# Graph-attention merge, layer normalization and gate product as one stage, with self-loop logits computed one stage earlier

## The chip, the cores and the metric

The kernel runs on one core of a Trainium2 chip. The metric is the device time of one execution in microseconds (us), lower is better. Before the change it is 4644.37 us, the median of three runs (4642.67 to 4645.29). The engines are called PE (TensorE, matrix products), DVE (VectorE), ACT (ScalarE), POOL (GpSimd) and SP (SyncE, which only issues DMAs here).

## The reference, cut to what matters

The program is a four-layer block over N = 6250 nodes with F = 256 features: graph attention, a mixture of experts, a graph maximum, a second mixture of experts, each behind a layer normalization and added to x. The change touches the end of the attention and the start of the first mixture:

```python
def _L0_gnn_ref(x, edge_index, W_l, b_l, W_r, b_r, att, bias):
    x_l = (x @ W_l + b_l).reshape(N, H, C)          # H = 4 heads, C = 64
    x_r = (x @ W_r + b_r).reshape(N, H, C)
    loop = jnp.arange(N)                            # one self-loop per node
    src = jnp.concatenate([edge_index[0], loop])    # 100000 edges sorted by dst
    dst = jnp.concatenate([edge_index[1], loop])
    e = jax.nn.leaky_relu(x_l[src] + x_r[dst], 0.2)
    logits = jnp.einsum('ehc,hc->eh', e, att)
    m = jax.ops.segment_max(logits, dst)
    a = jnp.exp(logits - m[dst])
    alpha = a / jax.ops.segment_sum(a, dst)[dst]
    return jax.ops.segment_sum(alpha[:, :, None] * x_l[src], dst) + bias
...
x = x + _L0_gnn_ref(_layernorm(x), edge_index, ...)
x = x + _L0_ffn_ref(_layernorm(x)[None], ...)[0]    # gates = softmax(xn @ gW + gb), top 2 of 4
```

## The kernel before, in words

The nodes lie in NT = 49 tiles of P = 128 nodes, in NG = 7 groups of TU = 7 tiles. The program is a row of blocks; a block ends on all engines before the next begins. Within a block each engine has a queue of its own and semaphores set the order between them; that order is written out by hand. There is no planner.

- *Projection* (lines 516 to 691) normalizes x, makes the rows x_l (with the linear part 0.2 att.x_l in four further columns, XW = 260) and x_r, and stores them as `xl_tab` and `xr_tab` in device memory. `bias_lr` holds b_l and b_r and is added at L678. DVE begins with `stats(0)`.
- *Softmax over edges* (lines 694 to 997) works by steps of 128 edges and stores, for each step and node, a partial sum of weighted rows, the sum of weights and the maximum: rows of SW = 264 columns in `soft_tab`. What crosses an edge tile is settled by the next stage.
- *Carry stage* (lines 1000 to 1102). POOL gathers the last rows of the edge tiles (L1035). PE turns their maxima (L1046), DVE copies them (L1093), runs two scans (L1095, L1096) and a subtraction, ACT takes the exponential, PE turns it back, DVE weights the rows (L1101), PE sums them in 98 matmuls (L1058), ACT copies each of seven results (L1070) and SP stores `soft_carry`. Beside it SP loads X (6.25 MB), the residual stream, which then stays in SBUF.
- *Merge stage* (lines 1105 to 1239), a loop over the seven groups. SP loads the group's own rows of both tables (`ol`, `orr`, L1138). POOL gathers for each tile the end row of its nodes from `soft_tab` (`ge`) and from `soft_carry` (`gc`), 14 gathers a group (L1152), two buffers each. DVE makes the self-loop logit: sum (L1191), times att (L1205), reduction (L1207), plus the linear part (L1208); ACT does the relu between (L1173). Then come small steps on 28 columns (L1211 to L1224) around an exponential on ACT (L1177), the weighting of the three parts (L1227, 128x1792 each), the sum of the parts on PE by 24 matmuls with the identity (L1164), and the addition to X (L1235). The attention bias is added to X at L1230. The sum on PE of group g starts only when DVE is done with X of group g - 1 (`s_mfree`).
- *Gate stage*, `gated("gate0", ...)` through `norm_phase` (lines 377 to 514): all 49 statistics on DVE (L413), one variance step for all tiles (L417 to L429, root on ACT), then for each tile normalize (L434), two transposes on PE (L493), two copies on ACT (`xts` L470 and the kept `XT` L472), the product with the gate weights, four columns wide (L508), and the bias addition (L1280). SP loads the mixture's weights beside it.
- The mixture follows at line 1329 and reads `gate`, `XT` and X.

Of the kernel before, what the change touches and what calls it, by code (L numbers as in the profile page):

```python
# [26 lines left out]
P = 128  # L27
# [17 lines left out]
TU = 7  # L45
# [39 lines left out]
def graph_block_kernel(nc, a, out):  # L85
    ctx = ExitStack()
    with ctx:
# [58 lines left out]
        def alone(eng):  # L146

            eng.sem_inc(settle, 1)
# [20 lines left out]
        src_s, dl_s = sb("src_s", [P, NS]), sb("dl_s", [P, NS])  # L169
        node_of = sb("node_tile_of_step", [1, NS], I32)  # L170
# [5 lines left out]
        xrc, xc = ExitStack(), ExitStack()  # L176
        xr_hi, xr_lo = sb("xr_hi", [P, NT, F], F32R, c=xrc), sb("xr_lo", [P, NT, F], F32R, c=xrc)
        xg = sb("xg", [P, 3, TU, F], c=xc)
        w_lr = sb("w_lr", [P, KF, 2 * F], c=xc)
        bias_lr = sb("bias_lr", [P, 2, F], c=xc)  # L180

# [17 lines left out]
        with ExitStack() as c:  # L199
# [22 lines left out]
            def _(sp):  # L222
# [15 lines left out]
                load(sp, bias_lr[:, 1, :], row(a["L0_gnn_b_r"], F))  # L238
                load(sp, att_b[:, :], row(a["L0_gnn_att"].rearrange("h c -> (h c)"), F))
# [292 lines left out]
        with ExitStack() as c:  # L532
# [86 lines left out]
            def _(dve):  # L619
# [380 lines left out]
        X = sb("X", [P, NT, F])  # L1000
        s_tail, s_cg, s_lr, s_cpn, s_cm, s_ct, s_ce, s_cx, s_cb, s_cw, s_cs, s_cr = (sem(n) for n in (
            "x_tail_cleared", "run_rows_landed", "run_dst_broadcast", "run_masks_ready", "run_maxima_turned", "run_top_step",
            "run_exponents_ready", "run_exp_ready", "run_weights_turned_back", "run_rows_weighted", "run_sum_ready", "run_sum_copied"))
        nc.clear_and_free_semaphores(soft_sems)
        with ExitStack() as c:
            rw = sb("run_rows", [NQ, KQ, SW], c=c)
            lr = sb("last_dst_of_tiles", [P, NE_T], c=c)
            lo = sb("last_dst_in_order", [H, NE_T], c=c)
            cpen = sb("run_penalty", [H, NE_T + 1], c=c)
            mo, mf, mt = (sb(n, [H, NE_T], c=c) for n in ("run_max", "run_running", "run_top"))  # L1010
            we, wx = sb("run_ex_in", [H, NE_T], c=c), sb("run_ex_out", [H, NE_T], c=c)
            same = sb("same_run", [NQ, KQ, NE_T], c=c)
            crow = sb("crow", [NQ, KQ, SW], c=c)
# [1428 lines left out]
```

## Time and profile before

| what | us |
|---|---|
| median of three runs | 4644.37 |
| the profiled execution | 4646.41 |
| its span in the trace | 4644.8 |
| PE busy | 3043.4 |
| DVE busy | 2845.7 |
| POOL busy | 2344.8 |
| ACT busy | 1423.9 |

The span runs from the first to the last instruction of the trace; the execution's own time has a little around it. Busy times of different engines overlap. The page's shares are averages over all stages, and the change touches a stretch of about 330 of 4645 us, so the views that count are those of that stretch. Times in the trace are counted from the span's start. PEclk is the TensorE clock that was granted, as a share of 2.4 GHz.

### The profile page before, as it was taken

How to read it: one execution, taken by the hardware profiler on the slowest of the kernel's cores; microseconds unless marked ns; L12 is line 12 of the kernel's file. 1: busy time of each engine (PE TensorE's matmuls, PEld its weight loads, DVE VectorE, ACT ScalarE, POOL GpSimd, SP SyncE). 2: the span in 40 equal slices, each digit the busy share in tenths (PEclk: the TensorE clock that was granted, in tenths of full speed). 3: DMA queues.
4: the chain of work that ended last, by engine and by line, in shares of the span. 5: the costliest groups of instructions: out<-in, count | busy, mean ns of one | idle time of the engine just before them, and what ended most of it. 6: DMA issues, size and time to landing. Idle time of an engine off the chain costs nothing. (4 is left out here: it accounts for less than half of the span.)

```text
span 4644.8 us, 68383 instructions
## 1 busy us (share of the span) xinstructions
PE 3043.4 (66%) x14965; PEld 2162.0 (47%) x14966; DVE 2845.7 (61%) x4909; ACT 1423.9 (31%) x3833; POOL 2344.8 (50%) x2672
## 2 busy tenths in 40 slices
PE   4789999999994468996000000000758889999988
PEld 2345555555552255554000000000636569999976
DVE  5879999999983753226344444443234338888842
ACT  1523333333330032222000000000243138888841
POOL 1377777777753700000677777776710543333354
PEclk9989999999996758998555555555866999999999
DMA  4767777777764500001566666665403148788853
GB/s 126 253 184 221 225 221 221 225 221 222 224 194 146 158 20 0 0 0 48 174 208 209 207 206 210 208 207 187 119 20 149 66 137 238 237 237 237 237 159 104
DMA packets 542423, 774.29 MB, mean 167 GB/s; under 512 B 66644, under 2 KB 439661, under 8 KB 542363
## 3 DMA queue, kind: packets, MB, share of 16 engines
q1 hardware_dynamic: 437003, 472.20, 31.6%
q0 software_dynamic: 105360, 301.40, 22.3%
q8 instruction: 24, 0.39, 0.0%
q14 instruction: 36, 0.29, 0.0%
HBM read 486.33 MB, written 287.05 MB: 167 GB/s over the span
## 5 line engine op out<-in xcount | busy, mean ns | idle before, releaser
L829 POOL DMA_INDIRECT xl<-xl_tab,gather_index x832 | 836.2, 1005 | 300.4 <-issue 196.3
L1563 POOL DMA_INDIRECT mb<-xp_tab,max_gather_index x784 | 750.5, 957 | 240.5 <-issue 221.1
L1606 PE MATMUL ft<-ident,last_max 128*128 128x128 f32 x2 | 0.7, 432 | 1006.1 <-PEq L1532 1006.1
L799 PE MATMUL segment_sum<-xl,same 128*128 128x260 f32 x1664 | 479.6, 412 | 53.7 <-ACT state L861 41.9
L1606 PEld LDWEIGHTS ft<-ident,last_max 128*128 128x128 f32 x2 | 0.3, 202 | 1006.5 <-issue 1006.5
L768 PE MATMUL zp<-xl,ident 128*128 128x512 f32 x832 | 439.7, 610 | 18.2 <-DVE q L915 10.3
L2221 PE MATMUL eh<-xt,ew_split 128*128 128x256 f32 x2736 | 397.9, 281 | 8.3 <-DVE xt L2297 8.3
L2335 POOL CAST ew_split<-ew_raw 128x256 fp32r<-128x256 f32 x458 | 211.7, 463 | 374.3 <-DVE ew_split L2293 225.3
L2206 PE MATMUL ey<-ew_split,eh_split 128*128 128x256 f32 x2736 | 395.0, 280 | 0.2 <-DVE eh_split L2311 0.2
L771 PE MATMUL zp<-xr_hi,onehot 128*128 x832 | 385.0, 485 | 0.0
L1585 DVE SCALAR_TENSOR_TENSOR mb<-mb,keep 128x256 f32<-128x256 f32 x672 | 326.5, 486 | 90.2
L866 ACT ACTIVATE state<-segment_sum 128x260 f32<-128x260 f32 x832 | 322.4, 388 | 193.1 <-PE segment_sum L799 172.1
L799 PEld LDWEIGHTS segment_sum<-xl,same 128*128 128x128 f32 x1664 | 259.2, 190 | 259.7 <-ACT state L866 141.0
L2221 PEld LDWEIGHTS eh<-xt,ew_split 128*128 128x128 f32 x2736 | 352.1, 189 | 8.7 <-DVE xt L2297 8.7
L2206 PEld LDWEIGHTS ey<-ew_split,eh_split 128*128 128x128 f32 x2736 | 352.9, 188 | 0.3 <-issue 0.3
L2293 DVE TENSOR_TENSOR ew_split<-ew_raw,ew_split 128x512 fp32r<-128x512 f32 x458 | 322.6, 705 | 10.7 <-POOL ew_split L2335 10.7
L1739 ACT ACTIVATE wlr_t<-ltb 128x512 f32<-128x512 f32 x2 | 1.1, 594 | 1018.2 <-PE ltb L1701 1018.2
L1578 DVE COPY max_gather_index<-src_i 128x7 int32 x112 | 19.6, 175 | 473.4 <-DMA mb<-xp_tab,max_gather_index 473.4
L2311 DVE TENSOR_TENSOR eh_split<-eh_full,eh_split 128x256 fp32r<-128x256 f32 x456 | 245.3, 538 | 79.0 <-ACT eh_split L2276 77.0
L915 DVE SCALAR_TENSOR_TENSOR q<-zp,att 128x1024 f32<-128x1024 f32 x208 | 244.1, 1214 | 8.2 <-issue 7.8
L1555 POOL MEMSET zero_row<- 1x512 f32 x1 | 0.5, 514 | 483.7 <-POOLq L384 483.7
L919 DVE TENSOR_REDUCE lgr<-q 128x32 f32<-128x2048 f32 x104 | 237.8, 2286 | 3.6
(435 smaller groups left out, 6453.4 us busy)
## 6 DMA issues: line engine op xcount, KB each, us to landing
soft_tab<-state SPq DMA_DIRECT2D x208, 528.0 KB
max_tab<-mb SPq DMA_DIRECT2D x112, 896.0 KB
ew_raw<-in_L_ffn_W1p SPq DMA_DIRECT2D x228, 256.0 KB, 4.9
ew_raw<-in_L_ffn_W2p SPq DMA_DIRECT2D x114, 256.0 KB, 5.0
ew_raw<-in_L_ffn_W2p SPq DMA_DIRECT2D x57, 512.0 KB, 6.3
dlb<-dl_tab SPq DMA_DIRECT2D x104, 256.0 KB, 4.4
slot_x<-slot_zeros SPq DMA_DIRECT2D x19, 768.0 KB, 19.9
xs<-slot_x SPq DMA_DIRECT2D x57, 256.0 KB, 3.9
```

What stands on the lines that cost most here:

```text
L768: nc.tensor.matmul(zp[h][:, t:t + 2, :], ident[:, :], xl[:, k, h * HS + t:h * HS + t + 2, 0:F], start=True, stop=False)
L771: nc.tensor.matmul(zp[h][:, t + d:t + d + 1, :], onehot[:, h, t + d, :], xr_hi[:, bass.ds(n, 1), :], start=False, stop=False)
L799: nc.tensor.matmul(ob[t % 2][:, 0:XW], same[:, t, :], xl[:, k, t, :], start=True, stop=True).then_inc(s_o, 1)
L829: pool.indirect_dma_start(xl[:, k, t, :], None, xl_tab, bass.IndirectOffsetOnAxis(ix[:, k, t:t + 1], 0)).then_inc(s_row[k][t // HS], 16)
L866: nc.scalar.activation(state[:, t // HS, t % HS, 0:XW], ob[t % 2][:, 0:XW], ACT.Copy).then_inc(s_evo, 1)
L915: nc.vector.scalar_tensor_tensor(out=q[:, h * HS:(h + 1) * HS, :], in0=zp[h][:, :, :], scalar=0.0, in1=att8[:, :].unsqueeze(1).broadcast_t ...
L1563: pool.indirect_dma_start(mb[:, b, t, :], None, xp_tab, bass.IndirectOffsetOnAxis(ix[:, b, t:t + 1], 0)).then_inc(s_mrow[b], 16)
L1585: nc.vector.scalar_tensor_tensor(out=mb[:, k, t, :], in0=prev, scalar=keep[:, bass.ds(e, 1)], in1=mb[:, k, t, :], op0=ALU.mult, op1=ALU.ma ...
L2206: m = nc.tensor.matmul(yp[b][:, j, :], hs[:, q % RW, h_, j * P:(j + 1) * P], ws[:, slot, w_, F:2 * F], start=(q == 0 and j == 0 and i == 0 ...
L2221: m = nc.tensor.matmul(hp[f % 2][:, 0:ST], ws[:, f % RW, w_, k * P:(k + 1) * P], xt[:, b, x_, k, :], start=(k == 0 and i == 0), stop=(k == ...
L2293: nc.vector.tensor_tensor(ws[:, f % RW, LO, :], wr[:, b, f, :], ws[:, f % RW, HI, :].bitcast(F32), ALU.subtract).then_inc(s_wlo, 1)
L2311: nc.vector.tensor_tensor(hs[:, f % RW, LO, :], hf[:, f % 2, :], hs[:, f % RW, HI, :].bitcast(F32), ALU.subtract).then_inc(s_hlo, 1)
```

## The change

The merge stage and the gate stage become one block, and part of the merge moves forward:

- *Projection*: SP loads the attention bias in the preparation stage. DVE adds it to b_l and subtracts it from b_r before `stats(0)`. Since the weights of a node sum to one, the bias then comes out with the weighted rows; x_l + x_r is as before. The additions to X (L1230) go.
- *Carry stage*: SP loads own rows of groups 0 and 1 of both tables ahead of X, of group 2 behind X, and of groups 3 to 6 behind the store of `soft_carry`, each once the logits of two groups before are done. POOL, after the row gathers and the memset, issues the seven end-row gathers of groups 0, 1 and 2, and adds x_l to x_r for each of the seven groups. DVE makes the logits (relu and att in one instruction, reduction, small sum): group 0 before its wait for the run maxima, groups 1 to 6 after the weighting L1101, and waits for the last. Large temporaries of the stage lie in the space of `XT`.
- *New stage*: `ge` has three buffers, `gc` and `ol` two. SP loads `ol` again. POOL gathers `gc` of two groups, then per group `gc` two ahead and `ge` three ahead. Everything is unrolled. PE: the sums of group g + 1, then transposes and gate products of group g. The product reads `XT`, so ACT copies a tile once. Statistics, variance and normalization go by groups of seven tiles, with four buffers for the normalized tile.
- `src_s`, `dl_s` and `node_of` are freed with `xr_hi` after the softmax stage. The functions `group_loop`, `gated` and `norm_phase` stay for later stages.

```diff
@@ preparation and projection
+                load(sp, gat_bias[:, :], row(a["L0_gnn_bias"], F))
...
+                dve.wait_ge(loaded, total["loaded"])
+                for s, op in enumerate((ALU.add, ALU.subtract)):
+                    v(nc.vector.tensor_tensor(bias_lr[:, s, :], bias_lr[:, s, :], gat_bias[:, :], op))
                 stats(0)
@@ carry stage, SP
+                def own_rows(g):
+                    w = slice(g * TU, (g + 1) * TU)
+                    if g >= 2:
+                        sp.wait_ge(s_sl, g - 1)
+                    sp.dma_start(ol[:, g % 2], own_l[:, w, :]).then_inc(s_ol[g % 2], 16)
+                    sp.dma_start(orr[:, g % 2], own_r[:, w, :]).then_inc(s_or[g % 2], 16)
+                own_rows(0)
+                own_rows(1)
                 load(sp, X[:, 0:NT - 1, :], a["x"][0:(NT - 1) * P, :].rearrange("(t p) f -> p t f", p=P))
                 sp.wait_ge(s_tail, 1)
                 load(sp, X[0:TAIL, NT - 1, :], a["x"][(NT - 1) * P:N, :])
+                for g in range(2, SELF_FIRST + 2):
+                    own_rows(g)
                 sp.wait_ge(s_cr, KQ + 1)
                 store(sp, soft_carry[0:NE_T, :].rearrange("(q k) f -> q k f", k=KQ), crow[:, :, :])
+                for g in range(SELF_FIRST + 2, NG):
+                    own_rows(g)
@@ carry stage, POOL
                 nc.gpsimd.memset(X[:, NT - 1, :], 0.0).then_inc(s_tail, 1)
+                for g in range(NG):
+                    if g < NM:
+                        end_rows(pool, g)
+                    pool.wait_ge(s_ol[g % 2], 16 * (g // 2 + 1))
+                    pool.wait_ge(s_or[g % 2], 16 * (g // 2 + 1))
+                    nc.gpsimd.tensor_tensor(orr[:, g % 2], orr[:, g % 2], ol[:, g % 2, :, 0:F], ALU.add).then_inc(s_sz, 1)
@@ carry stage, DVE
+                v(nc.vector.tensor_scalar(att8[:, :], att_b[:, :], 1.0 - SLOPE, None, ALU.mult))
+                def self_logits(g):
+                    b, w = g % 2, slice(g * TU, (g + 1) * TU)
+                    dve.wait_ge(s_sz, g + 1)
+                    nc.vector.scalar_tensor_tensor(out=orr[:, b], in0=orr[:, b], scalar=0.0,
+                                                   in1=att8[:, :].unsqueeze(1).broadcast_to([P, TU, F]),
+                                                   op0=ALU.max, op1=ALU.mult).then_inc(s_sq, 1)
+                    dve.wait_ge(s_sq, g + 1)
+                    step(nc.vector.tensor_reduce(self_l[:, w, :], orr[:, b].rearrange("p t (h c) -> p t h c", h=H), AX.X, ALU.add))
+                    nc.vector.tensor_tensor(self_l[:, w, :], self_l[:, w, :], ol[:, b, :, F:XW], ALU.add).then_inc(s_sl, 1)
...
+                for g in range(SELF_FIRST):      # SELF_FIRST = 1
+                    self_logits(g)
                 dve.wait_ge(s_cm, 1)
...
+                for g in range(SELF_FIRST, NG):
+                    self_logits(g)
+                dve.wait_ge(s_sl, NG)
@@ new stage, SP and POOL
+                own_rows(0)                      # ol alone; from g = 2 behind s_msum >= g - 1
+                own_rows(1)
+                load(sp, wg[:, :, :], a["L0_ffn_gW"].rearrange("(k p) n -> p k n", p=P))
+                load(sp, gb[:, :], row(a["L0_ffn_gb"], 4))
+                total["gate0"] = total["loaded"]
+                for g in range(2, NG):
+                    own_rows(g)
+                sp_more(sp)
...
+                run_rows(0)                      # seven gathers of gc each
+                run_rows(1)
+                pool_more(pool)
+                for g in range(NG):
+                    if g + 2 < NG:
+                        pool.wait_ge(s_msum, g + 1)
+                        alone(pool)
+                        run_rows(g + 2)
+                    if g + NM < NG:              # NM = 3
+                        end_rows(pool, g + NM)
@@ new stage, PE
+                def total_(g):
+                    if g:
+                        pe.wait_ge(s_xadd, g)
+                    for n, x in enumerate((ge[:, g % NM], gc[:, g % 2], ol[:, g % 2])):
+                        pe.wait_ge(s_mw, g * 3 + n + 1)
+                        for w in pairs:
+                            m = nc.tensor.matmul(sump[:, w, :], ident[:, :], x[:, w, 0:F], start=(n == 0), stop=(n == 2))
+                    m.then_inc(s_msum, 1)
+                def gates(g):
+                    for t in range(g * TU, (g + 1) * TU):
+                        turn(t)
+                        if t:
+                            product(t - 1)
+                total_(0)
+                pe.wait_ge(loaded, total["gate0"])
+                for g in range(1, NG):
+                    total_(g)
+                    gates(g - 1)
+                gates(NG - 1)
+                product(NT - 1)
@@ new stage, ACT
+                exp(0)
+                for g in range(1, NG):
+                    exp(g)
+                    rest(g - 1)                  # root of the variance, then seven copies to XT
+                rest(NG - 1)
@@ new stage, DVE
+                def added(g):
+                    w = slice(g * TU, (g + 1) * TU)
+                    dve.wait_ge(s_msum, g + 1)
+                    nc.vector.tensor_tensor(X[:, w, :], X[:, w, :], sump[:, :, :], ALU.add).then_inc(s_xadd, 1)
+                    dve.wait_ge(s_xadd, g + 1)
+                    for t in range(g * TU, (g + 1) * TU):
+                        v(nc.vector.bn_stats(st6[:, t, :], X[:, t, :]))
...
+                def normalize(g):
+                    w = slice(g * TU, (g + 1) * TU)
+                    dve.wait_ge(s_gd, g + 1)
+                    step(nc.vector.reciprocal(rstd[:, w], tmp[:, w]))
+                    for t in range(g * TU, (g + 1) * TU):
+                        if t >= 4:
+                            dve.wait_ge(s_gt, t - 3)
+                        nc.vector.tensor_scalar(xn[:, t % 4, :], X[:, t, :], mean[:, t:t + 1], rstd[:, t:t + 1],
+                                                ALU.subtract, ALU.mult).then_inc(s_gn, 1)
+                        if t >= 3:
+                            take(t - 3)          # waits for product(t - 3), adds the gate bias
+                exponents(0)
+                weights(0)
+                for g in range(NG):
+                    if g + 1 < NG:
+                        exponents(g + 1)
+                    added(g)
+                    if g + 1 < NG:
+                        weights(g + 1)
+                    variance(g)
+                    normalize(g)
```

## Rows read from the trace of the kernel before

**Rows 1.** Busy time by stage: carry, merge, gate (start:end and length in us).
```profile
core 0: us, PE busy (x) PEld busy (x) DVE busy (x) ACT busy (x) POOL busy (x), PEclk, DMA share, GB/s
1405.00:1467.00 62.00, 30.31 (x133) 23.98 (x133) 16.39 (x22) 3.76 (x9) 7.70 (x8) 0.70 0.45 139
1467.00:1653.00 186.00, 82.05 (x168) 37.85 (x168) 127.50 (x140) 13.78 (x14) 128.94 (x112) 0.69 0.51 141
1653.00:1736.00 83.00, 61.21 (x295) 57.99 (x295) 46.09 (x157) 33.23 (x101) 0.71 (x3) 0.51 0.07 19
```

**Rows 2.** Timeline of the carry stage: start us, us, engine, line, out<-in, [idle before <-releaser].
```profile
1416.42 0.92 POOL L1035 DMA_INDIRECT run_rows<-soft_tab,last_row  x1 [0.30 <-issue]
1417.34 0.64 POOL L1037 MEMSET X<- 128x256 f32 x1
...
1424.08 1.54 DVE L1093 COPY run_max<-tm 4x448 f32<-4x448 f32 x2 [5.15 <-PE tm L1046]
...
1432.97 2.02 DVE L1101 TENSOR_TENSOR run_rows<-run_rows,run_back 112x1792 f32<-112x1792 f32 x1
...
1458.97 0.39 ACT L1070 ACTIVATE crow<-run_sum 112x260 f32<-112x260 f32 x1 [2.68 <-PE run_sum L1058]
```

**Rows 3.** Timeline of the merge stage's start and first group.
```profile
1467.44 0.40 SPq L1138 DMA_DIRECT2D ol<-xl_tab  x1
1468.68 1.00 POOL L1152 DMA_INDIRECT ge<-soft_tab,ie  x1 [0.83 <-POOL ic L1147]
...
1475.44 2.03 DVE L1191 TENSOR_TENSOR orr<-orr,ol 128x1792 f32<-128x1792 f32 x1 [40.45 <-DMA orr<-xr_tab]
...
1487.38 0.94 POOL L1152 DMA_INDIRECT gc<-soft_carry,ic  x1 [0.30 <-issue]
...
1490.83 0.19 DVE L1211 TENSOR_TENSOR mtop<-ge,gc 128x28 f32<-128x28 f32 x1 [7.30 <-DMA gc<-soft_carry,ic]
...
1493.56 2.03 DVE L1227 TENSOR_TENSOR ge<-ge,wexp 128x1792 f32<-128x1792 f32 x1
...
1497.44 2.02 DVE L1227 TENSOR_TENSOR ol<-ol,wexp 128x1792 f32<-128x1792 f32 x1
...
1504.35 3.17 PE L1164 MATMUL merge_sum<-ol,ident 128*128 128x512 f32 x8
...
1507.56 2.02 DVE L1235 TENSOR_TENSOR X<-X,merge_sum 128x1792 f32 x1 [4.01 <-PE merge_sum L1164]
```

**Rows 4.** Groups of instructions by line in the merge stage (busy us, mean ns).
```profile
L1207 DVE TENSOR_REDUCE self_l<-orr 128x28 f32<-128x1792 f32 x7 | 14.1, 2020 | 0.2
```

**Rows 5.** Timeline of the gate stage, and its table load among the groups by line.
```profile
1654.45 15.78 DVE L413 BATCH_NORM_STATS2 st6gate<-X  x48 [0.20 <-issue]
...
1670.26 0.24 DVE L417 TENSOR_TENSOR meangate<-st6gate 128x49 f32<-128x49 f32 x1
...
1672.44 1.06 DVE L434 TENSOR_SCALAR xngate<-X,meangate,rstdgate 128x256 f32<-128x256 f32 x3
...
1734.69 0.16 DVE L1280 TENSOR_TENSOR gate<-mm_ps0gate,gate_gb 128x4 f32<-128x4 f32 x1 [0.69 <-PE mm_ps0gate L508]
...
L461 ACT ACT_TABLE_LOAD x1 | 1.3, 1283 | 18.3 <-PEq L1121 18.3
```

**Rows 6.** One line of the projection stage (duration ns min/median/max, first and last start).
```profile
L656 DVE TENSOR_TENSOR xr_lo<-proj_row,xr_hi x49: 414/416/418, 97.4 to 226.8; 128x256 fp32r<-128x256 f32 x49
```

**Rows 7.** POOL and DVE beside each other: two lines of the last expert stage, one gather.
```profile
L2335 POOL CAST ew_split<-ew_raw x458: 386/401/857, 3795.2 to 4459.4; 128x256 fp32r<-128x256 f32 x153
...
L2311 DVE TENSOR_TENSOR eh_split<-eh_full,eh_split x456: 407/556/641, 3801.5 to 4462.3; 128x256 fp32r<-128x256 f32 x152
...
1496.71 1.63 POOL L1152 DMA_INDIRECT gc<-soft_carry,ic  x1 [0.30 <-issue]
```

**Rows 8.** Busy time by 2 us around the second group's sums in the merge stage.
```profile
1522.00:1524.00 2.00, 2.00 (x3) 0.67 (x2) 2.00 (x2) 0.00 (x0) 1.69 (x2) 0.50 0.37 76
...
1532.00:1534.00 2.00, 0.00 (x0) 0.00 (x0) 1.98 (x1) 0.00 (x0) 1.59 (x2) 1.00 0.51 91
1534.00:1536.00 2.00, 0.00 (x0) 0.00 (x0) 1.37 (x1) 0.00 (x0) 1.17 (x4) 0.75 0.50 93
```

More of the change, by code:

```diff
@@ L180, in graph_block_kernel @@
         bias_lr = sb("bias_lr", [P, 2, F], c=xc)
+        gat_bias = sb("gat_bias", [P, F], c=xc)
         def load_x(sp, g):
@@ new lines, in graph_block_kernel, with part, end_rows @@
+        ol = sb("ol", [P, 2, TU, XW], c=mc)
+        self_l = sb("self_l", [P, NT, H], c=mc)
+        xt_flat = XT[:, :, :].rearrange("p k n -> p (k n)")
+        cut = [0]
+        def part(rows_, *shape):
+            n = int(np.prod(shape))
+            v_ = xt_flat[0:rows_, cut[0]:cut[0] + n]
+            cut[0] += n
+            return v_ if len(shape) == 1 else v_.rearrange("q (k n) -> q k n", k=shape[0])
+        def end_rows(pool, g):
+            for j in range(TU):
+                t = g * TU + j
+                pool.indirect_dma_start(ge[:, g % NM, j, :], None, soft_tab,
+                                        bass.IndirectOffsetOnAxis(idx_end[:, t:t + 1], 0)).then_inc(s_ge[g % NM], 16)
@@ L1165, in trip, with turn, product @@
                     m.then_inc(s_msum, 1)
-                group_loop(pe, trip)
+                def turn(t):
+                    pe.wait_ge(s_gn, t + 1)
+                    if t >= 2:
+                        pe.wait_ge(s_ge_t, t - 1)
+                    for k in range(KF):
+                        m = nc.tensor.transpose(xt_ps[t % 2][:, k * P:(k + 1) * P], xn[:, t % 4, k * P:(k + 1) * P], ident[:, :])
+                    m.then_inc(s_gt, 1)
+                def product(t):
+                    pe.wait_ge(s_ge_t, t + 1)
+                    if t >= 2:
+                        pe.wait_ge(s_gu, t - 1)
+                    for k in range(KF):
+                        m = nc.tensor.matmul(mm_ps[t % 2][:, 0:4], XT[:, k, t * P:(t + 1) * P], wg[:, k, :],
+                                             start=(k == 0), stop=(k == KF - 1))
+                    m.then_inc(s_gm, 1)
@@ new lines, in take @@
+                def take(t):
+                    dve.wait_ge(s_gm, t + 1)
+                    nc.vector.tensor_tensor(gate[:, t, 0:4], mm_ps[t % 2][:, 0:4], gb[:, :], ALU.add).then_inc(s_gu, 1)
+                def normalize(g):
+                    w = slice(g * TU, (g + 1) * TU)
+                    dve.wait_ge(s_gd, g + 1)
+                    step(nc.vector.reciprocal(rstd[:, w], tmp[:, w]))
+                    for t in range(g * TU, (g + 1) * TU):
+                        if t >= 4:
[4 more added lines that the diff above has]
+                            take(t - 3)
@@ new lines, in _ @@
+                dve.wait_ge(loaded, total["gate0"])
+                exponents(0)
[8 more added lines that the diff above has]
+                    normalize(g)
+                for t in range(NT - 3, NT):
+                    take(t)
+                dve.wait_ge(s_gu, NT)
@@ L1245, in top_two @@
+                v.wait()
+                total["v"] = v.n
+        mc.close()
         def top_two(step, pr, eq, sels, vals, r0, kk, rank, ne):
```

233 lines of the change are left out of this document (108 added, 125 removed).

## The prediction

> **What bounds the kernel now.** The edits touch one stretch of the program, so I read the busy times by stage first [rows 1]: the carry stage (62 us), the merge stage (186 us) and the gate stage (83 us). In none of them does one engine work all the time: in the merge stage DVE is busy 127.5 of 186 us, in the gate stage 46.1 of 83 and PE 61.2. They are chains, so the timeline decides, not the sums.
>
> In the carry stage [rows 2] the chain is: the last row gather issued at 1416.42, the maxima copied at 1424.08, the rows weighted at 1432.97, 98 matmuls, the last copy at 1458.97, the store.
>
> The merge stage takes 186/7 = 26.6 us a group, its start-up included. Its start [rows 3]: first gather at 1468.68, fourteen of them by 1488.3, `mtop` at 1490.83. Then, in the group, the three weightings run from 1493.56 to 1499.46 and PE ends its sums at 1507.5, 8.1 us after DVE had weighted the last part; DVE adds them to X at 1507.56. DVE meanwhile adds the bias and does `self_z`, and after the sum the self-loop product and the reduction for the next group, 2.02 us each [rows 4]. So the self-loop logits and the bias are five full passes over 1792 columns a group, four on DVE and one on ACT; two of the four hide PE's tail.
>
> The gate stage begins with 49 statistics in a row (16 us), then nearly 2.2 us of variance steps, then 49 tiles in 62.3 us, from 1672.44 to 1734.69, 1.27 us each [rows 5]; PE runs there at a granted clock of 0.51 [rows 1], the lower level, 1.2 GHz, and is the bound.
>
> **The change, part by part.** I work the times on the axis of the profile.
>
> *Projection stage.* Two 256-column sums stand on DVE before the first statistics, 0.41 us each, issued some 0.35 us apart [rows 6]: +0.7 us. The wait for `loaded` is one that PE has there already, and the added load on SP is one of eleven ahead of a long stage: nothing.
>
> *Carry stage.* SP issues four own-row loads before the X load, 3.7 MB. A pair lands 8.0 us after its issue (1467.44 to 1475.44) [rows 3], so group 0 is there at 1415, in time. POOL is what comes late. After its seven row gathers and the memset (1418.0) [rows 2] it issues seven gathers of group 0, at 0.95 + 0.30 = 1.25 us each: 8.8 us, until 1426.8. Only then comes its sum over 128x1792. The trace has no two-input sum on POOL. Bounds: a copy of 256 columns there takes 0.386 us at best [rows 7], so 2.7 us for seven such with one input, and 5.4 if the second input costs as much again. I take 4.0, the middle: 1430.8. The page "GPSIMD Engine Reference" of the Trainium skill (section on elementwise cycle accounting) gives 4497 ns for such an add over 2048 columns, an estimate of 3.9 us for 1792; the sum by it would be the same within half a microsecond.
>
> DVE has `self_logits(0)` placed ahead of its wait for the maxima: product 2.02, reduction 2.02 (as L1207) and a small sum, 4.3 us, until 1435.1. The copy of the maxima, which ran at 1424.08, starts 11.0 us later, and the whole chain with it. That is a wait added to the stage's own chain: behind it on DVE stand the scans and the weighting, and PE's 98 matmuls, ACT's copies and the store wait for these.
>
> POOL's second sum then falls at 1439.6 to 1443.6, after its seven gathers of group 1, on DVE's scans and subtraction (1436.7 to 1441.3 by the shift), which read two tensors of SBUF. A DVE sum with two such inputs that takes 0.407 us alone takes 0.556 in the median beside POOL's copies, and a POOL gather goes from 0.95 to 1.63 us beside DVE's weightings [rows 7]. Between 0 and 4 us, the length of the sum; I take 2. The last carry copy ends at 1459.4 + 13 = 1472.4.
>
> SP waits for that copy before it loads own rows 3 to 6. Pair 3 lands 8.0 us later, plus some 1.5 behind the carry store: 1482. Sum 4.0, logits 4.3: 1490.3. Pair 4 (5.4 us behind pair 3 in the queues) gives logits(4) at 1495.9; only that frees the buffer for pair 6: landed 1503.9, summed 1507.9, logits(6) 1512.2. The next block's first gather goes out at about 1513.1 (before: 1468.68). **Carry stage: +44.4 us.** None of it is hidden: the stage ends with these logits.
>
> *Merge and gate as one.* Start: seven gathers instead of fourteen, 8.8 us, and 2.5 until landed as for the last before `mtop` [rows 3]: first exponents at 1524.4, weighting from 1527.1 (2.7 later), to 1533.0, PE's sums done 8.1 later, 1541.1. X sum 2.0 and seven statistics at 0.33 [rows 5]: 1545.5. weights(1): small steps 1.4, weighting 5.9: W(1) = 1552.8.
>
> From there the period goes through PE, since total_(g+1) stands ahead of gates(g) in its queue. DVE finishes weights(g+1); PE needs 8.1 more. DVE's variance and first three normalizations (3 us) lie beside that, and its fourth waits for a product PE has not begun. Then PE turns four tiles and makes their products. At 1.2 GHz a tile is 1.27 us [rows 5], so four take 5.1 to 5.4; at 2.4 GHz I estimate 3.3, from halving the cold durations and leaving the copy between. The clock stays up about 3 us past the sums: it is 1.00 at 1532 to 1534 and 0.75 on average in the next 2 us, with PE idle [rows 8]. I take 4.5. Then DVE: exponents 1.0, X sum and statistics 4.4, small steps 1.4, weighting 5.9: 12.7. Period 8.1 + 4.5 + 12.7 = 25.3 us, where before a group cost 26.6 in merge and 83/7 = 11.9 in gate. The third gather buffer costs and buys nothing here: POOL needs at most 14 gathers a period, 17.5 to 21 us, and runs a group ahead. Own rows (one load, not two) are issued two groups ahead. ACT's exponential and root use different tables, 1.3 us a load [rows 5], twice a period; the loads lie beside DVE's added() and weights(), with about a microsecond to spare.
>
> W(6) = 1552.8 + 5 x 25.3 = 1679.3. PE's tail 8.1, four tiles 4.5, X sum and statistics 4.4, variance and root 1.9: 1698.2. The last group's seven tiles at 1.27 and 2.0 until the first is out: 1709.1, against 1734.85. **Merge and gate: 266.2 to 196.1, -70.1 us.** Sum: +0.7 + 44.4 - 70.1 = -25.0 us. The profiled execution took 4646.4 us (span 4644.8), so 4621.4; on the median of the runs, 4644.4, that is 4619.4.
>
> **Rivals.** *Faster, the clock.* PE's work per period goes from about 12 us in 26 to 18 in 25, so the sums may start at 2.4 GHz. Then PE ends 5.6 us after DVE, not 8.1 (three times 3.17, begun 3.9 before DVE ends) [rows 3], and four tiles take 3.3: 3.7 less in each of five periods, and some 10 less in the first and the last tail and the last seven tiles: -25 - 28 = -53, 4591. For it: the load. Against it: the gate stage keeps PE busy for 62 us and stays at 0.51 [rows 1].
>
> *Slower, the same clock the other way.* The small transposes and four-column products between the sums hold the clock at 1.2 GHz through the sums too. At 0.50 PE does 3 of these matmuls in 2 us [rows 8], and eight take 3.17 us at the higher level [rows 3]: twice as long, so 24 take 16 to 18 us, not the 12 of today: the tail becomes 14. Seven tails of +6 and gates at 5.4: +47 on the forecast, 4666. It decides once the tail is over 11.7 us (7 x 3.6 eats the 25). For it: 0.51 in the gate stage. Against it: the sums are as dense as today, and today the clock rises within 4 us of them after 12 us of idleness.
>
> *No change, the shared port.* By "SBUF — State Buffer" of the Trainium skill, section "Who interferes with whom", a DVE instruction with two SBUF inputs and a GpSimd instruction that reads SBUF exclude each other for the whole instruction. The trace agrees in direction [rows 7]. As a mechanism of this kernel: POOL's sum holds off the scans, and each DVE product holds off POOL's next sum, so that each of the seven logits costs up to 2 us more in a chain that nothing hides; with a sum of 5.4 us (+6) this is +6 + 2 x 5 = +16: 4635.
>
> *The change does less than it says.* If exp(g+1) waits for its table each time, +1.3 a period, +8: inside the forecast's range.
>
> **How the numbers follow.** A measurement of this kernel tells 0.2%, 9.3 us, from no change. Forecast 4619, own range 4605 to 4634: 0.50. Faster clock 4591: 0.17. Port 4635: 0.20, half of it within 0.2%. Slow clock 4666: 0.13. Faster 0.71, same 0.13, slower 0.16. The range 4590 to 4648 holds the first three and leaves the slow clock out.
>
> **What would show it.** Right: the copy of the run maxima 11 to 13 us later in its stage; the carry stage's last instruction a small DVE sum with the wait before it on own rows or on POOL; the new stage in periods of 25 us in which DVE waits for PE's product once a group, for some 9 us. Wrong: a POOL sum far from 4 us; a period under 22 or over 29; the granted clock at 0.5 through a whole `merge_sum`. If the self-loop logits end with the carry store, the +44 is wrong; if DVE is never idle between normalizations, the PE tail is.

## The result, and the profile after

The changed kernel takes 4611.74 us, the median of four runs (4610.37 to 4614.61); the kernel before took 4643.52 beside it (4641.05 to 4645.29). The ratio is 0.9933, its 95% interval 0.9916 to 0.9950: 31.8 us faster, where 25.0 were forecast (4619.4 us). The profiled execution has a span of 4612.9 us against 4644.8. Of the last two kernels below one execution each, of 7966.88 and 7085.45 us, is left out of every number, and so is the profile of the first of the two, which is of that execution.

In the table below "carry" runs from the first own-row or X load of the carry stage to the first gather of the stage behind it, and "merge and gate" from there to the first reduction over the gate values, in the profiled execution.

| kernel | carry | merge and gate | span | median |
|---|---|---|---|---|
| before | 61.5 | 266.8 | 4644.8 | 4643.52 |
| after | 108.0 | 191.7 | 4612.9 | 4611.74 |
| after, profiled again | 106.8 | 190.1 | 4612.9 | 4614.60 |

So the carry stage costs 46.5 us more, and the fused stage gives 75.1 back. The sum, -28.6, leaves some 3 us of the 31.9 outside; in the second execution it is -31.3, and nothing is left outside. Differences of 3 us between two executions of one kernel are thus the grain of this view. The part behind the stretch, which the experiments leave alone, takes 2904 to 2913 us in the profiled executions.

The busy times by stage, to be set beside [rows 1] (start:end and length, then busy us of each engine, granted clock, DMA share, GB/s), of the kernel after:

```profile
1405.00:1514.00 109.00, 30.93 (x133) 24.36 (x133) 49.38 (x44) 3.76 (x9) 61.19 (x36) 0.62 0.71 221
1514.00:1706.50 192.50, 124.89 (x463) 79.31 (x463) 116.55 (x309) 36.20 (x74) 82.76 (x79) 0.69 0.50 97
```

Before, merge and gate together had DVE busy for 173.6 us and PE for 143.3; now it is 116.6 and 124.9, in a stage 76 us shorter. No engine is full in it. The carry stage, which had DVE busy for 16.4 of 62 us, now has 49.4 of 109.

The timeline of the carry stage after, picked rows of DVE, POOL and SP (answers to [rows 2]; start us, us, engine, line, op, out<-in, [idle before <-releaser]):

```profile
1426.23 3.98 POOL L1117 TENSOR_TENSOR orr<-orr,ol 128x1792 f32<-128x1792 f32 x1
1430.24 2.03 DVE L1162 SCALAR_TENSOR_TENSOR orr<-orr,att_self 128x1792 f32<-128x1792 f32 x1 [11.83 <-POOL orr L1117]
1430.37 2.73 POOL L1061 DMA_INDIRECT ge<-soft_tab,idx_end  x1 [0.16 <-issue]
1434.46 1.53 DVE L1185 COPY run_max<-tm 4x448 f32<-4x448 f32 x2
1436.02 1.78 DVE L1187 TENSOR_TENSOR_SCAN run_running<-run_penalty,run_max 4x784 f32<-4x784 f32 x1
1441.64 3.98 POOL L1117 TENSOR_TENSOR orr<-orr,ol 128x1792 f32<-128x1792 f32 x1
1443.35 2.01 DVE L1193 TENSOR_TENSOR XT<-XT,run_back 112x1792 f32<-112x1792 f32 x1
...
1470.45 0.32 SPq L138 DMA_DIRECT2D soft_carry<-XT  x1
1481.94 3.95 POOL L1117 TENSOR_TENSOR orr<-orr,ol 128x1792 f32<-128x1792 f32 x1 [21.92 <-DMA orr<-xr_tab]
1487.00 4.78 POOL L1117 TENSOR_TENSOR orr<-orr,ol 128x1792 f32<-128x1792 f32 x1 [1.10 <-DMA orr<-xr_tab]
1490.04 1.77 DVE L1167 TENSOR_TENSOR self_l<-self_l,ol 128x28 f32<-128x28 f32 x1
1495.92 0.19 DVE L1167 TENSOR_TENSOR self_l<-self_l,ol 128x28 f32<-128x28 f32 x1
1499.35 3.95 POOL L1117 TENSOR_TENSOR orr<-orr,ol 128x1792 f32<-128x1792 f32 x1 [7.58 <-DMA orr<-xr_tab]
1504.84 4.34 POOL L1117 TENSOR_TENSOR orr<-orr,ol 128x1792 f32<-128x1792 f32 x1 [1.54 <-DMA orr<-xr_tab]
1507.45 1.78 DVE L1167 TENSOR_TENSOR self_l<-self_l,ol 128x28 f32<-128x28 f32 x1
1513.33 0.19 DVE L1167 TENSOR_TENSOR self_l<-self_l,ol 128x28 f32<-128x28 f32 x1
```

The first logits wait 11.83 us for POOL's sum, and the copy of the maxima stands behind them: 1434.46, before 1424.08. Behind the store nothing runs but own rows, sums and logits, for 43 us, in two rounds of two groups that each begin with a wait on a DMA (21.92 and 7.58 us). The small sum of 28 columns takes 0.19 us alone and 1.77 where POOL's sum runs: at 1490.04 it ends at 1491.8, as POOL's sum does (1487.00 + 4.78).

One group of the new stage, picked rows of DVE and PE (answers to [rows 3] and [rows 5]):

```profile
1576.67 2.02 DVE L1348 TENSOR_TENSOR ge<-ge,wexp 128x1792 f32<-128x1792 f32 x1
1578.84 5.97 PE L1268 MATMUL merge_sum<-ge,ident 128*128 128x512 f32 x8 [7.09 <-DVE ge L1348]
1580.55 2.02 DVE L1348 TENSOR_TENSOR ol<-ol,wexp 128x1792 f32<-128x1792 f32 x1
1584.65 3.17 PE L1268 MATMUL merge_sum<-gc,ident 128*128 128x512 f32 x8
1587.66 3.17 PE L1268 MATMUL merge_sum<-ol,ident 128*128 128x512 f32 x8
1591.43 0.16 DVE L1372 TENSOR_TENSOR gate<-mm_ps0gate,gbgate 128x4 f32<-128x4 f32 x1 [6.14 <-PE mm_ps0gate L1282]
1594.14 0.16 DVE L1372 TENSOR_TENSOR gate<-mm_ps0gate,gbgate 128x4 f32<-128x4 f32 x1
1595.09 2.01 DVE L1353 TENSOR_TENSOR X<-X,merge_sum 128x1792 f32<-128x1792 f32 x1
```

The same stretch by 2 us (columns as in the windows above; the clock is the third number from the end), answers to [rows 8]:

```profile
1582.00:1584.00 2.00, 2.00 (x3) 0.67 (x2) 1.66 (x9) 0.21 (x1) 1.70 (x2) 0.50 0.24 68
1584.00:1586.00 2.00, 2.00 (x7) 1.14 (x6) 1.25 (x6) 0.00 (x0) 1.58 (x2) 0.91 0.49 139
...
1590.00:1592.00 2.00, 2.00 (x16) 1.57 (x14) 0.52 (x2) 0.69 (x2) 0.38 (x1) 1.00 0.03 7
1592.00:1594.00 2.00, 2.00 (x21) 1.91 (x21) 1.48 (x6) 1.06 (x4) 1.51 (x2) 1.00 0.97 285
1594.00:1596.00 2.00, 2.00 (x13) 1.90 (x13) 1.76 (x8) 1.03 (x4) 1.58 (x2) 0.65 1.08 294
```

DVE ends weighting at 1582.6. But for the variance steps and three normalizations it then waits until 1591.43, 6.14 us of it in one piece, for the first gate product, which stands behind the sums on PE; the first eight matmuls of the sums run at the 1.2 GHz level. The tiles behind the sums then go at 0.68 us each (four from 1591.43 to 1594.14), at a granted clock of 1.00. The ends of the third weighting lie at 1538.2, 1558.2, 1582.6, 1606.7, 1630.8, 1654.7 and 1678.7: periods of 20.0, 24.4, 24.2, 24.0, 24.0 and 23.9 us.

### The profile page after: what moved, and what is told of

Its sections match the earlier page's. It is cut to its first block and busy times, and to the rows that moved or that the text cites. A ratio compares the mean times of both kernels' runs of the same rounds, so it can differ in the third digit from the quotient of the medians.

```text
span 4612.9 us, 67632 instructions
## 1 busy us (share of the span) xinstructions
PE 3020.8 (65%) x14965; PEld 2143.0 (46%) x14966; DVE 2826.9 (61%) x4946; ACT 1414.5 (31%) x3793; POOL 2361.5 (51%) x2665
```

## The experiments

**The bias alone.** Question: what do the seven bias additions (14 us of DVE) cost? Edit on the kernel before:

```diff
+                for s, op in enumerate((ALU.add, ALU.subtract)):   # ahead of stats(0)
+                    v(nc.vector.tensor_tensor(bias_lr[:, s, :], bias_lr[:, s, :], gat_bias[:, :], op))
...
-                    step(nc.vector.tensor_tensor(xg, xg, bias[:, :].unsqueeze(1).broadcast_to([P, TU, F]), ALU.add))
```

> One part of the change alone, on the kernel before: the bias is added to b_l and taken from b_r in the projection stage, and the seven additions of 1792 columns to X in the merge stage go. Theory: in the merge loop that addition (2.02 us) lies beside PE's sums, for which DVE then waits 3.5 to 4 us a group, so DVE only waits longer: 0 in the seven groups, +0.7 us from the two sums ahead of the first statistics, so 4644 within 2 us. Rival, that each pass on DVE counts: 7 x 2.02 = -14 us, 4630.

Measured: 4642.86 us (4636.32 to 4645.75), ratio 0.9982 (0.9973 to 0.9991). The kernel before took 4651.13 us (4644.90 to 4657.01) beside this run and the three that follow, 7.6 more than beside the changed kernel, so these four are read by their ratio to it. In the traces the stretch goes from 328.2 to 326.6 us (carry 59.4, merge and gate 267.2), the span from 4644.8 to 4643.0. The timed gap, 4 to 12 us, is larger than what the traces show, and what makes the rest is open. What they do show lies ahead of the loop: in the kernel before, DVE waits for the bias, loaded at 1464.15, before it frees the first buffers for SP and POOL, and the first gather goes out 9.3 us behind the carry store (1459.38 to 1468.68); without that load it is 6.3 (1459.79 to 1466.05). SP in the kernel before:

```profile
1459.38 0.33 SPq L138 DMA_DIRECT2D soft_carry<-crow  x1
1464.15 0.36 SPq L134 DMA_DIRECT2D gat_bias<-in_L_gnn_bias  x1
1467.44 0.40 SPq L1138 DMA_DIRECT2D ol<-xl_tab  x1
```

The loop itself did not move: from the first group's weighting to the last it takes 143.0 us before and 142.9 here. Who DVE waits for shows why (waited for, us in total, times, longest), first in the kernel before:

```profile
DVE X L1235 <- PE merge_sum L1164: 29.3, 7, 6.4
```

and in the kernel with the bias alone:

```profile
DVE X L1237 <- PE merge_sum L1167: 47.1, 7, 8.4
```

Seven additions of 2.02 us (14.1) went, and the wait for PE's sums grew by 17.8. The addition itself had been free, and the rival of -14 us is out; the load of its operand had not.

**The first logits later.** The two kernels ask what the 10.4 us in front of the maxima cost. Edit on the kernel after, in the first of them (the second line only in the second, which also loads own rows 2 and 3 ahead of the store):

```diff
-        SELF_FIRST = 1
+        SELF_FIRST = 0
...
-                for g in range(2, SELF_FIRST + 2):     # and range(SELF_FIRST + 2, NG) behind the store
+                for g in range(2, 4):                  # and range(4, NG)
```

> The changed kernel with self_logits(0) behind the weighting instead of ahead of the wait for the run maxima (SELF_FIRST = 0; own rows of group 2 are then loaded behind the carry store too). Theory: the copy of the run maxima comes 10.4 us earlier and the store with it (1460 instead of 1470.5), but the stage ends with the own-row rounds behind the store, and these now start from pair 2 instead of pair 3: rounds of pairs 2, 4, 6 instead of 3, 5 (6), so one more half round. End of stage at about 1509 instead of 1513.5: -4 to -5 us against the changed kernel, 4607. Rival, that the wait of the chain is what the stage costs: -10 to -11 us, 4601.

> The changed kernel with SELF_FIRST = 0 and with the own rows of groups 2 and 3 issued ahead of SP's wait for the carry copies. Theory (the end of the carry stage is the chain own rows, POOL sum, logits, buffer free, and SP's wait for the carry copies starts it late): the store goes out at about 1460, pairs 4 and 5 right behind it with their buffers already free, then one round for pair 6: the stage ends at about 1492 instead of 1513.5, -21 us, 4591. Rival, that it is bound by POOL's instructions (28 gathers at 1.25 and 7 sums at 4.0 = 63 us from 1408, so 1471 plus the last logits 4.3) would give the end at 1476, -37 us, 4575; the rival that only the early wait costs: -10, 4601.

Measured: 4621.70 us (4619.22 to 4623.35), ratio 0.9940 (0.9926 to 0.9954), carry 111.1; and 4611.38 (4605.23 to 4611.57), ratio 0.9911 (0.9897 to 0.9924), carry 98.9. The changed kernel has 0.9933: by the ratios the first is some 3 us slower and the second some 10 us faster, as the carry stages are (+3.1 and -9.1). The intervals overlap, so the differences are read from the traces. Both expectations missed; the second comes near its rival of -10. In both the store leaves 8 us earlier in its stage (55.3 and 55.5 us from the start, instead of 63.7). What the stage costs is a chain of rounds: two groups are loaded, summed and reduced, and only then are the buffers free. From the first sum of one round to that of the next it is 17.4 to 17.6 us (after the change 1481.94 to 1499.35; 19.7 in the round whose product is held, below), and a last round of one group is 5.9 us shorter than one of two. The first kernel starts its rounds 8.7 us earlier, but must load five groups behind the store and has three rounds for two: its last one begins 9.0 us later. In the second, groups 4 and 5 are ready to go behind the store, but their buffers are not free: the logits of groups 2 and 3 end only at 1474.1 and 1478.3, since POOL's sums for them begin at 1462.02, behind all 21 gathers of end rows. Its last round begins 3.1 us earlier than after the change and has one group for two: 9.0 us.

The second kernel's DVE and POOL also show the two engines excluding each other (picked rows):

```profile
1430.74 4.78 POOL L1117 TENSOR_TENSOR orr<-orr,ol 128x1792 f32<-128x1792 f32 x1
1431.80 4.54 DVE L1189 TENSOR_TENSOR XT<-run_max,run_top 4x784 f32<-4x784 f32 x1
...
1462.02 7.90 POOL L1117 TENSOR_TENSOR orr<-orr,ol 128x1792 f32<-128x1792 f32 x2
...
1466.05 5.77 DVE L1162 SCALAR_TENSOR_TENSOR orr<-orr,att_self 128x1792 f32<-128x1792 f32 x1 [10.10 <-POOL orr L1117]
```

The product, 2.02 us alone, starts after POOL's first sum and ends at 1471.82, 1.9 us behind POOL's second one (1469.92). The subtraction behind the scans, 0.96 us after the change, takes 4.54 here (4.54 in the first kernel too): POOL's second sum falls on the carry chain, as the prediction had feared for the changed kernel, and the store leaves 8 us earlier instead of 10.4.

**A warmer PE.** Six more matmuls of 512 columns ahead of each group's sums, so that the clock has risen before they begin:

```diff
                     if g:
                         pe.wait_ge(s_xadd, g)
+                        for w in WARM * [pairs[0]]:            # WARM = 6, result overwritten
+                            nc.tensor.matmul(sump[:, w, :], ident[:, :], X[:, 0:2, :], start=True, stop=True)
```

> The changed kernel with six additional matmuls of 512 columns on PE ahead of each group's sums (their result is overwritten by the sums), in the 7 us in which PE waits for the first weighting. Theory (each period goes through PE's sums, the first eight of which run at 1.2 GHz until the clock has risen): the granted clock is 1.0 when the sums start, they end 5.6 us after DVE's last weighting instead of 8.1, the period goes from 24.1 to 21.6: 6 x 2.5 = -15 us against the changed kernel, 4597. Rival, that the clock rises only with the sums or that DVE has no slack: 0, 4612; if the added matmuls hold up the sums, +5.

Measured: 4613.02 us (4610.58 to 4618.79), ratio 0.9925 (0.9911 to 0.9938), merge and gate 185.9 us, periods of 22.5, 23.7, 23.8, 22.2 and 23.0. PE in two groups:

```profile
1573.40 8.38 PE L1267 MATMUL merge_sum<-X,ident 128*128 128x512 f32 x12 [1.74 <-DVE X L1356]
1581.61 3.17 PE L1271 MATMUL merge_sum<-ge,ident 128*128 128x512 f32 x8
...
1597.12 8.46 PE L1267 MATMUL merge_sum<-X,ident 128*128 128x512 f32 x12 [1.70 <-DVE X L1356]
1605.42 3.17 PE L1271 MATMUL merge_sum<-ge,ident 128*128 128x512 f32 x8
```

The real sums now run at the upper level, as wanted, but the warming takes 8.4 us, mostly at the lower one, and holds them back: they start at 1605.42, 2.6 us behind DVE's first weighting (ended at 1602.82), so the tail behind the last weighting is 7.9 us for 8.1. In the periods of 22.5 and 22.2 the clock was still up for part of the warming, and it was short enough (7.08 us in the first). The stage gains 5.8 us of the 15 expected (4.2 against the changed kernel's second profile). The ratio, 0.9925 for 0.9933, would be 4 us, and its interval does not tell it from none. So the sums at the lower clock seem to be part of the period, but this is a poor way to get them back.

**Control, and the third gather buffer.** These two and the two kernels below were timed together:

```diff
-        NM = 3
+        NM = 2
```

> The changed kernel itself once more, as the reference for the three kernels beside it. Expected: 4612 us (4610 to 4616), 31 to 32 us below the kernel before. If it comes out more than 4 us from that, the other kernels are read against this run and not against the first one.

> The changed kernel with two buffers for the gathered end rows instead of three; nothing else changes. Theory: in the fused stage the group's period of about 24.0 us is set by VectorE (weightings, normalization) and by TensorE's sums and transposes between them; the seven gathers of a group and the large adds keep GpSimd busy some 17 to 21 us of it, and the rows have landed long before they are wanted, so the third buffer buys nothing: 4612 +-2 us, periods of 24.0 +-0.3. Rival: with two buffers the end-row gathers of group g + 2 can only start behind the sums of group g, so they land late and every period grows by 2 to 4 us: six periods, 12 to 24 us, 4624 to 4636; the trace would then show VectorE's exponents (line 1284 and after) idle on the queue of the end rows in each group.

Measured: 4614.60 us (4612.54 to 4618.95) and 4616.14 (4610.14 to 4616.84), ratios to before 0.9936 and 0.9935, both with the interval 0.9922 to 0.9949; merge and gate 190.1 and 190.0. The third buffer buys nothing: with two, POOL still stands idle for 4.27 us before the gathers of a group (4.3 to 4.5 with three), and DVE waits for no end row: its waits on gathers are 16.9 us in all, on `gc` and at the stage's start, as after (16.6).

**The logits inside the fused stage.** Groups 0 and 1 are done in the carry stage behind the weighting; groups 2 to 6 in the new stage, after the third normalized tile of two groups before, just where DVE waited. So group 0's logits no longer stand ahead of the run maxima either, and the new stage's first own rows are already there when it begins. Edit on the kernel after, cut:

```diff
@@ carry stage, DVE (POOL's sums and SP's own rows 2 to 6 go)
-                for g in range(SELF_FIRST, NG):
+                for g in range(2):
                     self_logits(dve, step, g)
@@ self_logits
+                own_landed(dve, g)
+                own_sum(g)                       # on DVE; on POOL in the second kernel
@@ new stage, SP (for g = 2 to 6)
+                    sp.wait_ge(s_sl, g - 1)
                     sp.dma_start(ol[:, g % 2], own_l[:, g * TU:(g + 1) * TU, :]).then_inc(s_ol[g % 2], 16)
+                    sp.dma_start(orr[:, g % 2], own_r[:, g * TU:(g + 1) * TU, :]).then_inc(s_or[g % 2], 16)
@@ new stage, DVE, normalize(g)
+                        if t == g * TU + 2 and g + 2 < NG:
+                            self_logits(dve, step, g + 2)
```

> The changed kernel, with the self-loop logits taken out of the carry stage for groups 2 to 6: only groups 0 and 1 are computed there (behind the weighting of the matmuls' rows), groups 2 to 6 inside the fused stage, on VectorE alone (sum 1.9, weighted ReLU 1.9, reduction 2 us), placed in the 6 to 7 us in which VectorE waits for TensorE's sums and gates of a group. Theory: the carry stage goes from 108.0 us back to 61 to 65 (the kernel before: 61.5; the two groups' logits fit beside the matmuls' last columns and the store), the first exponents follow the first gathers by some 11.2 us instead of 14.9, because no own rows are loaded beside them, and the period stays at 24.0 to 25.0 since 6 us of work fill a wait of 6 to 7. Sum: -43 to -47, -3.7, 0 to +6: 45 us below the changed kernel, 4567 (4560 to 4573). Rival A: VectorE's wait isn't free, since what ends it is the transposes and gates that go by turns with VectorE's own copies: the 6 us then add wholly, five times 6 = +30, 4597. Rival B: the carry stage's length isn't set by the logits but by the store and the landing of the rows: carry stays above 90 us, 4600 or more.

> The same placement of the self-loop logits as in the kernel beside it (groups 0 and 1 in the carry stage, 2 to 6 in the fused one), but the sum of own left and right rows is GpSimd's (3.98 us for a group) as in the changed kernel, not VectorE's (about 1.9). Theory (GpSimd has no room, and its sum holds up VectorE's short instructions of two operands): GpSimd's 17 to 21 us of a 24 us period become 21 to 25, and the short additions that fall beside its sum take 1.8 us instead of 0.2: +0.5 to +1.5 a period, 3 to 8 us above the kernel with the sum on VectorE, 4570 to 4575. Rival: VectorE is what bounds the period, so 1.9 us less of it a period gives the same or less time: 0 to -8 us against the kernel with the sum on VectorE.

Measured, sum on DVE: 4562.21 us (4559.79 to 4566.58), ratio 0.9824 (0.9810 to 0.9837), 52.4 below the changed kernel timed with it and 83 below the kernel before. Carry 56.9 us, merge and gate 188.3, periods of 24.3, 24.1, 24.0, 23.9, 23.9: the same periods with 6.2 us more of DVE's work in five of the groups. Its DVE:

```profile
1579.41 0.40 DVE L1391 TENSOR_SCALAR xngate<-X,meangate,rstdgate 128x256 f32<-128x256 f32 x1
1579.73 2.02 DVE L1067 TENSOR_TENSOR orr<-orr,ol 128x1792 f32<-128x1792 f32 x1
1581.79 2.03 DVE L1075 SCALAR_TENSOR_TENSOR orr<-orr,att_self 128x1792 f32<-128x1792 f32 x1
1583.85 2.02 DVE L1079 TENSOR_REDUCE self_l<-orr 128x28 f32<-128x1792 f32 x1
1585.90 0.22 DVE L1080 TENSOR_TENSOR self_l<-self_l,ol 128x28 f32<-128x28 f32 x1
1586.05 0.15 DVE L1383 TENSOR_TENSOR gate<-mm_ps0gate,gbgate 128x4 f32<-128x4 f32 x1
```

The wait is filled to the last tenth: the gate value follows the logits with no idle time in its row. The first exponents come 11.9 us after the stage's first gather (1464.33 to 1476.20) instead of 14.9 (1514.68 to 1529.61); no own rows are loaded beside those gathers. The theory held; it was too careful by 7 us, mainly in the carry stage, which ends sooner than before the change: behind the store the first gather goes out after 5.4 us (1458.92 to 1464.33) for 9.3 before, where it stood behind the load of the bias.

Measured, sum on POOL: 4578.97 us (4573.95 to 4580.59), 16.8 above its neighbour: carry 62.1, merge and gate 196.8, periods of 25.3, 30.6, 26.9, 25.5 and 21.5. The theory had the sign and 3 to 8 us. What it had too small is what POOL's sum holds up. In the carry stage it is again the subtraction, 4.54 us for 0.96. In the new stage it is not only the short instructions (picked rows):

```profile
1582.50 5.04 POOL L1067 TENSOR_TENSOR orr<-orr,ol 128x1792 f32<-128x1792 f32 x1
1583.63 5.79 DVE L1359 TENSOR_TENSOR gc<-gc,wexp 128x1792 f32<-128x1792 f32 x1
1587.69 2.57 POOL L1085 DMA_INDIRECT ge<-soft_tab,idx_end  x1 [0.15 <-issue]
```

A weighting of 2.02 us takes 5.79 beside it: it ends at 1589.42, 1.9 us behind POOL's sum (1587.54), as if it had begun only then; and the gather ends 0.84 us behind the weighting. Three groups have such a weighting, 3.8 us longer each. "SBUF — State Buffer" of the Trainium skill, section "Who interferes with whom", says that a DVE instruction with two SBUF inputs and a GpSimd one that reads SBUF exclude each other as wholes; these rows agree. So do POOL's sums of 4.78 and 4.34 us, after the change, which end 3.82 us behind the DVE product that ran when they were issued.

**Is DVE the bound now?** The kernel with the sum on DVE once more, and with the six warming matmuls.

> The kernel with the self-loop logits of groups 2 to 6 on VectorE inside the fused stage, once more, as the reference for the one beside it. Expected: 4562 us (4558 to 4567).

> The kernel with the self-loop logits inside the fused stage, and six 512-column matmuls more ahead of each group's sums on TensorE (their result is overwritten), so that its clock has risen when the sums begin. With the logits in the carry stage the same six matmuls gave 5.8 us over the fused stage (191.7 to 185.9 us) and single periods of 22.2 to 22.5. Theory: now VectorE is busy 45.5 of 48.0 us (1553 to 1601 us), that is 22.75 us of a 24.0 us period, so warmer sums can save at most the 1.2 us of idle and dependent gaps a period, and the six matmuls hold the sums up where they come late: 0 +-3 us against the kernel beside it, 4559 to 4565. Rival: TensorE's sums (8.9 us, the first at half clock: 5.7 us of 3.2) still end the wait, and VectorE's logits only look like a full load: -6 us as before, 4556, with periods of 22.5 to 23 us.

Measured: 4563.05 us (4554.13 to 4568.29) and 4560.86 us (4552.44 to 4562.51), five executions each, ratios 0.9816 (0.9804 to 0.9829) and 0.9813 (0.9800 to 0.9825): no difference. Two busy rows over two periods, first with the logits inside the stage (from the profile of the first such run, above), then with the warming too:

```profile
1553.00:1601.00 48.00, 34.59 (x134) 21.80 (x133) 45.49 (x98) 11.47 (x22) 28.17 (x25) 0.71 0.75 172
```

```profile
1553.00:1601.00 48.00, 43.81 (x158) 25.18 (x157) 45.59 (x97) 11.48 (x22) 29.45 (x26) 0.86 0.73 171
```

The clock is higher (0.86 for 0.71), the period the same: DVE is busy 45.5 of 48 us and bounds the stage, as the theory said. With the warming PE ends its sums 7.0 to 7.2 us behind the last weighting instead of 8.0, and the next group's exponents begin 4.1 to 4.5 us behind the sums instead of 3.4: what PE gives back, DVE's logits take. With the logits outside the stage that stretch stayed at 3.4 in both kernels, so until then PE's tail did bound it. The two are close: with the sum on DVE and no warming, the sums still end 8.0 us behind the last weighting, and the gate value follows the logits at once.

## Why the prediction was right, and where not

*The sum.* Forecast -25.0, measured -31.8. Of the 6.8 us between them, 2.9 lie in the two stages (-28.6 in the profile, forecast -25.7) and 3.9 outside, where +0.7 was forecast and -3.2 is left. The second profile of the same kernel has -0.5 there, so these 3.9 us are not explained and may be the grain of the view.

*Projection, +0.7.* Too small to be seen, and not tested by itself.

*POOL's sum, 4.0 us between 2.7 and 5.4.* It took 3.98. The wait in front of the maxima was 10.4 us for 11.0.

*Contention, +2 on the scans.* Wrong in place. The scans kept their 1.78 us: the gather behind POOL's sum took 2.73 us instead of 0.95, since DVE's first product ran beside it, and two others beside the scans took 1.41 and 1.51, so that POOL's second sum began at 1441.64 and not 1439.6, behind the scans and the subtraction. That is luck: in the three kernels where the sum came earlier, the subtraction took 4.54 us for 0.96. The store left at 1470.45, not 1472.4. The contention came later instead, as 1.6 us on a small sum in two of the rounds and as POOL sums of 4.78 and 4.34 us.

*Behind the store.* The last logits ended at 1513.5 (1512.2), the first gather went out at 1514.68 (1513.1). The chain of own rows, sum, logits, own rows was read right, round by round; but own rows landed 11.5 us behind the store and not 9.5, which hid that the store had left 2 us early. Carry: +46.5 for +44.4.

*Start of the new stage.* The mis-sized term. I took 2.5 us from the last gather of the group's first seven until it had landed, as before the change; it was 6.2 (2.5 before, by [rows 3]). SP issues two loads of own rows there, and the kernel that has none there had 3.1; it differs in more than that. W(0), the end of the first group's third weighting, came at 1538.2, forecast 1533.0; 1.6 us of the delay come from the carry stage.

*The period, 25.3 us.* It was 24.1. PE's tail was 8.2 (8.1). The four tiles and DVE's work behind them were 3.4 and 12.5 (4.5 and 12.7): the granted clock stayed at 1.00 through the four tiles, so that the lower of the two tile times I had weighed, not the middle, was the true one. Five periods gave 6 us back, a little more than the start had lost (5.3 at W(1)): W(6) at 1678.7, forecast 1679.3. That two errors of one size met is luck. The wait for PE's product was forecast at some 9 us; the longest idle piece was 6.1 to 7.0.

*The end.* From W(6) to the last gate value: 27.2 us for 29.8; the four tiles took 3.3 (4.5), variance and root 1.4 (1.9), the last tiles 1.17 each (1.27). The last gate value is there at 1705.8, forecast 1709.1. Merge and gate: -75.1 for -70.1.

*The rivals.* The faster clock did not come for the sums (first eight at 5.97 us, the lower level) and came for the tiles. The slower clock did not come: in each group it rose 5 to 6 us after the sums began. The shared port is real and was worth more per instruction than I gave it, but in the changed kernel the carry chain met it only in the two short sums. In the kernel with POOL's sums inside the stage it held up both stages; that kernel takes 16.8 us more than the one with the sums on DVE, 13.7 of them in the two stages. The table loads lay beside DVE, as said. The chance of "faster", 0.71, does not follow from its parts, which add up to 0.77 (0.50, 0.17 and half of 0.20).

*What the sum did not ask.* I priced the 44 us of logits in the carry stage as the cost of the fusion. They were not: the fused period has 6 to 7 us a group in which DVE waits, and the prediction itself named a wait there. With the logits of five groups kept inside, the change is worth 83 us; the way it places them gives back 52. No run has the fusion by itself: the kernel of 83 us also has the cheaper logits (relu and att in one instruction) and the bias in the projection. The bias addition, too, had covered a wait; taking it out is worth 2 us in the traces and 4 to 12 by the timing.

## What to carry to other kernels

Before work is moved out of a loop, look in the loop's timeline for what it hides behind: passes that fill a wait are free there, and moved out they cost their whole length, and the loads that they wait for too, where two buffers make rounds of them. A pass taken from an engine that then only waits longer is worth nothing: count the gap that remains. A full pass with two SBUF inputs is better kept on DVE than given to POOL where DVE has such passes of its own.

## What the runs showed of the hardware

- A 128x1792 sum of two inputs on POOL took 3.95 to 4.00 us alone, and 4.07 to 5.04 where DVE's passes with two SBUF inputs ran when it was issued; on DVE it takes 2.02.
- A DVE instruction with two SBUF inputs beside it ended only with it or after it: 0.19 became 1.77, 0.96 became 4.54, 2.02 became 5.79. A reduction, with one input, was not held (1487.99, 2.02 us, beside POOL's 1487.00). The weighting whose second input is in PSUM (1443.35, 2.01 us, beside POOL's 1441.64) was not held.
- The same holds for the issue of a gather on POOL, which I had seen only as 0.95 becoming 1.63: one that starts while such a DVE pass runs ends 0.76 to 0.84 us behind it, but for a few that start in its first hundredths (1552.23 beside 1552.21, 0.95 us). One that started 1.0 us ahead of such a pass, beside the weighting with an input in PSUM, was held too (3.85 us, at 1440.00 in the second kernel with the first logits later). The gather at 1430.37 took 2.73 us and ended at 1433.10, 0.83 behind DVE's product (1430.24 + 2.03). "SBUF — State Buffer" of the Trainium skill, section "Who interferes with whom", says, as an inference, that DVE's `tensor_tensor` does not hold descriptor generation; the gathers here were held, and the measurement decides.
- SP needed 25.71 us to issue the X load (two DMAs, from 1411.59) with four own-row loads ahead of it, and 17.14 before the change without them: what stands behind a large load in that queue leaves that much later.

```profile
1411.59 25.71 SPq L134 DMA_DIRECT2D X<-in_x  x2
1437.35 3.70 SPq L1091 DMA_DIRECT2D ol<-xl_tab  x1
```
